# Spreading a weight quantiser over the cycles of an attention stage, and reordering the channel mix behind it

### Which function is being tuned?

```python
x = L0_attn_x                                             # 16 x 512 x 256
x = _layernorm(x + attention(x))
x = _layernorm(x + fp4_linear(silu(fp4_linear(x, w_gate)) * fp4_linear(x, w_up), w_down))
x = _layernorm(x + recurrence(x))
x = _layernorm(x + channel_mix(x))

def fp4_quant_dequant(x):                                 # of weights and activations
    xb = x.reshape(shape[:-1] + (shape[-1] // 16, 16))
    scale = jnp.maximum(jnp.max(jnp.abs(xb), axis=-1, keepdims=True) / 6.0, 1e-12)
    idx = jnp.searchsorted(_MID, jnp.abs(xb / scale))
    return (_GRID[idx] * jnp.sign(xb / scale) * scale).reshape(shape)

def attention(x):
    q, k, v = heads(x @ c_attn_w.T + c_attn_b)
    q_lat, k_lat, v_lat = q @ q2l_w.T + q2l_b, k @ kv2l_w.T + kv2l_b, v @ kv2l_w.T + kv2l_b
    q_lat, k_lat = rotary(q_lat), rotary(k_lat)
    att = softmax(causal((q_lat @ wqk_w.T + wqk_b) @ k_lat.T * 32 ** -0.5))
    return heads_joined((att @ v_lat) @ l2o_w.T + l2o_b) @ cproj_w.T + cproj_b

def channel_mix(x):                                       # x_prev is x one step of time earlier
    r = sigmoid((mu_r * x + (1 - mu_r) * x_prev) @ W_r)
    k = (mu_k * x + (1 - mu_k) * x_prev) @ W_k
    return r * (square(relu(k)) @ W_v)
```

### What does the change do?

1. The set-up block is gone. Its loads are split in two sets, its memsets go ahead of GpSimd's cycles, and its five groups of small matmuls with the VectorE and ScalarE steps between them go behind or into the cycles -4 to -1.
2. The weight quantiser has buffers of its own. Its arithmetic goes over chunks of 528 columns, eight chunks of seven pieces each, one piece at a place of a cycle from batch 1 to batch 10; its 34 transposes and the copies out of PSUM (all on ScalarE now) go into ten cycles of batches 11 to 14.
3. ScalarE, VectorE and GpSimd have their attention queues written out without a loop, and the counter `seen` is gone. ScalarE copies the keys out of PSUM ahead of the queries.
4. In the channel mix TensorE transposes the next tile between the W_k and the W_r matmuls, ScalarE copies that ahead of the gate, and the normalised rows move from VectorE to ScalarE, with two small GpSimd operations for their bias.

```diff
-        scratch = probsT[:].rearrange("p a h k -> p (a h k)")
-        quantiser = WeightQuantiser(nc, kept, scratch, ident, near, sem)
+        quantiser = WeightQuantiser(nc, ctx, kept, ident, sem)
-        with nc.Block() as block:
-            @block.gpsimd
-            def _(pool):
-                nc.gpsimd.memset(V[:, :, :, :, HEAD_DIM:HEAD_DIM + 1], 1.0)
...
+        def straight(step):
+            for i in range(-1, BATCH + 2):
+                step(i, i % 2, i // 2)
...
+                FIRST = ((w_qk16, a["c_attn_wT"].rearrange("(c p) n -> p c n", p=P)), (columns, a["columns"]), (w_lat, a["w_lat"]),
+                         (cos_sin, a["cos_sin"]), (w_qf, a["w_qf"]))
...
+                sp.dma_start(xT[:], a["xT"][0, :, :].rearrange("(c p) t -> p c t", p=P)).then_inc(xT_loaded, 16)
+                for dst, src in FIRST:
+                    sp.dma_start(dst[:], src).then_inc(first_loaded, 16)
+                for dst, src in THEN:
+                    sp.dma_start(dst[:], src).then_inc(loaded, 16)
...
+                        if is_cycle(i, g, 0):
+                            quantiser.load(sp, a)
...
-                            pool.sem_inc(seen, 1)
-                pipelined(pool, step, BATCH, 2, 1, 2)
+                straight(step)
...
                             await_cycles(act, turned_full, 12, i, g - 2, 12)
+                            act.wait_ge(K_full, cyc(1, i, g, 3))
+                            nc.scalar.activation(K[:, (g + 2) % GROUPS, :], far[2], ACT.Identity, bias=kv2l_b[:, 0:1]).then_inc(K_out, 1)
                             act.wait_ge(Q_full, cyc(1, i, g, 3))
                             nc.scalar.activation(Q[:, (g + 2) % GROUPS, :], far[1], ACT.Identity, bias=wqk_b[:, 0:1]).then_inc(Q_out, 1)
-                            act.wait_ge(K_full, cyc(1, i, g, 3))
-                            nc.scalar.activation(K[:, (g + 2) % GROUPS, :], far[2], ACT.Identity, bias=kv2l_b[:, 0:1]).then_inc(K_out, 1)
...
+                        if quantiser.turns_at(i, g) is not None:
+                            quantiser.copy_out(act, quantiser.turns_at(i, g), near[3])
...
+                dve.wait_ge(first_loaded, FIRST_LOADS)
+                nc.vector.tensor_scalar(w_qf[:], w_qf[:], LATENT ** -0.5, None, ALU.mult)
+                nc.vector.tensor_scalar(wqk_b[:], wqk_b[:], LATENT ** -0.5, None, ALU.mult).then_inc(w_ready, 1)
+                dve.wait_ge(loaded, LOADS)
+                nc.vector.tensor_copy(ident_bf[:], ident[:]).then_inc(w_ready, 1)
...
-                    if isinstance(i, int) and i == -1:
-                        for part in range(3):
-                            quantiser.arithmetic(dve, part)
...
+                        for piece in quantiser.pieces_at(i, g, 0):
+                            quantiser.arithmetic(dve, piece)
                         if runs(i, g, 1):
                             for t in range(GROUP):
                                 row_max(i, g + 1, t, 2, far[t], 0)
...
+                        for piece in quantiser.pieces_at(i, g, 1):
+                            quantiser.arithmetic(dve, piece)
                         if runs(i, g, 1):
                             for t in range(GROUP):
                                 row_max(i, g + 1, t, 1, near[t], 0)
...
-                    if isinstance(i, int) and i == -1:
-                        quantiser.arithmetic(dve, 3)
-                        quantiser.copy_out(dve, nc.vector.tensor_copy, 0)
-                pipelined(dve, step, BATCH, 2, 1, 2)
+                straight(step)
...
+                    if quantiser.turns_at(i, g) is not None:
+                        pe.wait_ge(exped, cyc(12, i, g, 4))
+                        quantiser.turn(pe, quantiser.turns_at(i, g), near[3])
...
+                            elif t == 3 and quantiser.turns_at(i, g) is not None:
+                                pe.wait_ge(quantiser.copied, quantiser.turns_at(i, g) + 1)
...
-                    if i == -1:
-                        pe.wait_ge(topped, 4 * GROUP)
-                        quantiser.turn(pe)
+                        if is_cycle(i, g, -4):
+                            pe.wait_ge(loaded, LOADS)
+                            nc.tensor.matmul(near[0][:, 0:P], kv2l_rep[:], l2o_rep[:], start=True, stop=True).then_inc(w_full, 1)
+                        if is_cycle(i, g, -3):
+                            pe.wait_ge(w_ready, 3)
...
@@ class WeightQuantiser @@
+    CHUNK = 33 * BLOCK
+    PIECES = 7
+    FIRST_BATCH = 1
...
+        places = [(b, g, n) for b in range(self.FIRST_BATCH, BATCH) for g in range(GROUPS) for n in range(2) if n == 0 or g > 1]
+        self.pieces = dict(zip(places, range(self.chunks * self.PIECES)))
+        last = places[len(self.pieces) - 1][0]
+        free = [(b, g) for b in range(last + 1, BATCH) for g in (0, 2, 3)]
+        self.turns = dict(zip(free, range(len(self.fills))))
...
+    def turn(self, pe, n, bank):
+        pe.wait_ge(self.done, 10 * self.chunks)
+        for m, (at, width) in enumerate(self.fills[n]):
+            out = self.nc.tensor.transpose(bank[0:width, m * P:(m + 1) * P], self.w[:, at:at + width], self.ident)
+        out.then_inc(self.turned, 1)
...
@@ def channel_mix @@
+                        nc.gpsimd.tensor_tensor(minus[:, s, :], zero[:], mv[:, s, :, 0], ALU.subtract)
                         nc.gpsimd.tensor_tensor(rstd[:, s, :], veps[:, s, :], exponent[:], ALU.pow).then_inc(rstd_ready, 1)
+                        nc.gpsimd.tensor_tensor(centre[:, s, :], minus[:, s, :], rstd[:, s, :], ALU.mult).then_inc(centre_ready, 1)
...
+                            out = nc.scalar.activation(y[:, s, q, :], z[:, s, q, :], ACT.Identity, bias=centre[:, s, q:q + 1], scale=rstd[:, s, q:q + 1])
...
-                            out = nc.vector.tensor_scalar(y[:, s, q, :], z[:, s, q, :], mv[:, s, q, 0:1], rstd[:, s, q:q + 1], ALU.subtract, ALU.mult)
...
                             out.then_inc(k_full, 1)
+                    if exists(i, 1):
+                        pe.wait_ge(x_loaded[(j + 1) % UNROLL], 16 * k + 16 * ((j + 1) // UNROLL + 1))
+                        for c in range(CC):
+                            if later(i, 1, 1):
+                                pe.wait_ge(xT_ready, 2 * i + (c + 1))
+                            for q in range(NT):
+                                out = nc.tensor.transpose(ps_turn[:, c, q * P:(q + 1) * P], x[:, (j + 1) % UNROLL, q, c * P:(c + 1) * P], ident[:])
+                            out.then_inc(turned, 1)
+                    if exists(i, 0):
                         pe.wait_ge(mixed_ready, 4 * i + 4)
```

More of the change, by code:

```diff
@@ L213, in attention @@
+        first_loaded, loaded = sem("first_loaded"), sem("loaded")
+        constants = sem("constants")
+        w_full, w_out, w_ready = sem("w_full"), sem("w_out"), sem("w_ready")
         xtok_loaded, xb_ready = sem("xtok_loaded"), sem("xb_ready")
@@ L223, in attention @@
         topped = sem("topped")
-        seen = sem("seen")
         shift_ready = sem("shift_ready")
@@ L292, in _ @@
             def _(pool):
+                nc.gpsimd.memset(shift[:], 0.0)
+                nc.gpsimd.memset(ones_bf[:], 1.0)
+                nc.gpsimd.memset(V[:, :, :, :, HEAD_DIM:HEAD_DIM + 1], 1.0)
+                nc.gpsimd.memset(V[:, :, :, :, HEAD_DIM + 1:], 0.0)
+                nc.gpsimd.memset(eps[:], LN_EPS)
+                nc.gpsimd.memset(exponent[:], -0.5)
+                nc.gpsimd.memset(zero[:], 0.0).then_inc(constants, 1)
+                pool.wait_ge(constants, 1)
+                pool.wait_ge(first_loaded, FIRST_LOADS)
                 def turn_keys(b, g):
@@ L346, in step @@
                         mine = probsT[:, g % 2, :, :]
+                        if is_cycle(i, g, -2):
+                            act.wait_ge(w_full, 2)
+                            nc.scalar.copy(cv[:].rearrange("p c n -> p (c n)"), near[2]).then_inc(w_out, 1)
+                            act.wait_ge(w_full, 3)
+                            nc.scalar.activation(by[:], near[0][:, 0:CC], ACT.Identity, bias=l2o_b[:, 0:1]).then_inc(w_out, 1)
+                            act.wait_ge(w_out, 2)
+                            nc.scalar.copy(by_all[:], by[:].unsqueeze(2).to_broadcast([P, CC, P])).then_inc(w_out, 1)
                         if g in (0, 1) and exists(i, 1):
@@ L429, in step @@
                 def step(i, j, k):
-                    if isinstance(i, int) and i == -1:
-                        for part in range(3):
-                            quantiser.arithmetic(dve, part)
                     for g in range(GROUPS):
                         ahead = (g + 1) % GROUPS
+                        if is_cycle(i, g, -3):
+                            dve.wait_ge(w_full, 1)
+                            nc.vector.tensor_tensor(bd_v[:], near[0][:, 0:P], blocks[:], ALU.mult).then_inc(w_ready, 1)
+                        if is_cycle(i, g, -1):
+                            dve.wait_ge(w_full, 4)
```

(124 more changed lines are left out.)

93 lines of the change are left out of this document (48 added, 45 removed).

### What does the profiler show before the change?

One profiled execution on the slowest core, in us unless ns is written; L12 is line 12 of the kernel. 1 busy time (PEld: TensorE's weight loads), 2 busy tenths in 40 slices (PEclk: granted clock), 3 DMA queues, 4 the chain that ended last, 5 costly groups with the idle time before them and its releaser, 6 DMA issues. The chain is left out here.

```text
span 2511.9 us, 90126 instructions
## 1 busy us (share of the span) xinstructions
PE 2343.1 (93%) x35328; PEld 1565.5 (62%) x35328; DVE 1643.7 (65%) x4604; ACT 1032.9 (41%) x2638; POOL 1132.3 (45%) x1577
## 2 busy tenths in 40 slices
PE   4799999999999999959999999998999999997996
PEld 2455555555555555536666666666777777775665
DVE  4767767676767677737888888882444444443888
ACT  1355555555555555522222222222444444442221
POOL 1244444444444444426777777772334343431222
PEclk8899999999999999989999999997999999998998
DMA  2001111111111111020000000000100101001222
GB/s 92 27 35 43 44 42 46 40 43 44 43 43 43 43 44 43 35 62 22 30 29 29 29 29 29 29 22 25 34 29 29 33 29 33 29 27 40 76 84 76
DMA packets 91391, 100.96 MB, mean 40 GB/s; under 512 B 8624, under 2 KB 78032, under 8 KB 91216
## 3 DMA queue, kind: packets, MB, share of 16 engines
q1 hardware_dynamic: 91216, 98.67, 12.0%
HBM read 48.31 MB, written 33.55 MB: 33 GB/s over the span
## 5 line engine op out<-in xcount | busy, mean ns | idle before, releaser
L1391 ACT ACTIVATE r_state<-ps_state 128x64 f32<-128x64 f32 x1024 | 229.8, 224 | 335.1 <-PE ps_state L1488 330.1
L1485 PE MATMUL ps_state<-r_state,later_pairs_a 64*64 64x32 f32 x8192 | 341.8, 221 | 21.2 <-ACT r_state L1391 12.7
L1485 PEld LDWEIGHTS ps_state<-r_state,later_pairs_a 64*64 64x64 f32 x8192 | 288.4, 135 | 102.8 <-issue 84.4
L419 DVE CUSTOM_DVE_ANT_0 ps_near<-ps_near,mask 128x512 f32<-128x512 f32 (+1 forms) x512 | 271.0, 589 | 116.7 <-PE ps_near L508 99.8
L1488 PE MATMUL ps_state<-r_state,later_pairs_a 64*64 64x32 f32 x8192 | 341.3, 222 | 0.0
L1488 PEld LDWEIGHTS ps_state<-r_state,later_pairs_a 64*64 64x64 f32 x8192 | 285.2, 135 | 0.0
L419 DVE CUSTOM_DVE_ANT_0 ps_far<-ps_far,mask 128x384 f32<-128x384 f32 (+1 forms) x512 | 198.8, 461 | 118.2 <-PE ps_far L508 118.2
L306 POOL TENSOR_SCALAR_AFFINE_SELECT probsT<-probsT 128x512 f32<-128x512 f32 x256 | 159.7, 637 | 241.7 <-ACT probsT L405 161.6
L297 POOL TENSOR_TENSOR k_sin<-K,cos_sin 128x512 f32<-128x512 f32 x64 | 81.2, 1269 | 272.0 <-ACT K L370 272.0
L1198 PE MATMUL ps_down<-kept_w_downT,f_hT 128*128 128x256 f32 (+1 forms) x768 | 189.0, 388 | 1.9 <-ACT f_hT L1110 1.9
L1105 ACT ACTIVATE f_silu<-ps_gate 128x704 f32<-128x704 f32 x64 | 48.5, 758 | 313.3 <-PE ps_gate L1190 309.7
(11 more groups left out here) (208 smaller groups left out, 5435.7 us busy)
## 6 DMA issues: line engine op xcount, KB each, us to landing
k_swap<-k_sin SPq DMA_DIRECT2D x128, 128.0 KB, 2.1
xT<-in_xT_dram SPq DMA_DIRECT2D x16, 512.0 KB, 3.7
xtok<-in_x_dram SPq DMA_DIRECT2D x16, 512.0 KB, 3.9
x_rows<-x SPq DMA_DIRECT2D x16, 512.0 KB, 2.8
f_x<-x_rows SPq DMA_DIRECT2D x64, 128.0 KB, 2.0
x_rows<-f_x SPq DMA_DIRECT2D x64, 128.0 KB, 1.7
r_x<-x_rows SPq DMA_DIRECT2D x64, 128.0 KB, 2.0
x_rows<-r_x SPq DMA_DIRECT2D x64, 128.0 KB, 1.9
```

Source lines behind the costliest of these rows:

```text
L419: nc.vector.tensor_tensor_reduce(bank[:, at:at + width], bank[:, at:at + width], mask[:, SEQ - width:SEQ], 1.0, -3e38, ALU.add, ALU.max, t ...
L1391: nc.scalar.activation(state[:, j % 2, banks, :, t, 0, :], sums[:, j % 2, banks, :, now], ACT.Tanh).then_inc(state_ready[t], 1)
L1485: nc.tensor.matmul(sums[half(v), j % 2, stays, c, now], A[half(v), 3 * q, c, :], last[half(v), stays, c, :], start=False, stop=True, skip_ ...
```

### How fast was the old version?

| | value |
|---|---|
| median of 3 runs | 2515.47 us (2510.13 to 2516.91) |
| the profiled execution's own time | 2513.65 us |
| its span in the trace | 2511.9 us |
| TensorE matmul (PE) busy | 2343.1 us (93%) |
| VectorE (DVE) busy | 1643.7 us (65%) |
| GpSimd (POOL) busy | 1132.3 us (45%) |
| ScalarE (ACT) busy | 1032.9 us (41%) |
| mean granted TensorE clock | 0.974 of full speed |

### What did the forecast say?

It took VectorE's quantiser to hold up the start and TensorE to be the limit inside the cycles and, after the change, in the channel mix; 42 + 8 - 10 + 17 = 57 us less, 2459 us, between 2441 and 2481.

### What happened to the run time?

New time over old: 0.9631, so faster.

The changed kernel takes 2421.09 us (median, 2419.01 to 2424.81) where the kernel before takes 2514.89 us beside it: a ratio of 0.9631, with a 95% interval of 0.9612 to 0.9650.

The account below looks back on a forecast made before the run.

Parts of the forecast that it names:

- The start: Set-up and first cycles: 14 us at the first pause, 15 at the second, 13 from block and loads; 42 us less.
- the two pauses: TensorE idling 12.65 us for query terms and 13.92 us for the last two quantiser steps; 14 and 15 us back.
- in the steady cycles TensorE hardly waits: Steady attention cycles: TensorE waits only 2.7 us twice in 250 us, once per loop pass on the other engines.
- The loops: Attention queues of the other engines: without loops TensorE's wait per loop pass goes, about 8 us less over attention.
- 2.7 us twice: TensorE's waits in 250 us of steady attention cycles, claimed once per pass of the other engines' loops.
- rival idea that queues without loops make every cycle shorter: Attention cycles, rival in a follow-up's forecast: 64 times 0.35 us on top, 30 to 33 us less; no chance given.
- The quantiser inside the cycles: Attention cycles: pieces fit VectorE's waits at no cost; 34 transposes (5.76 us) and ten copy waits add about 10 us.
- The channel mix: Channel mix: TensorE's 1.30 us wait per tile for VectorE's mixed input vanishes; 15 tiles, some 17 us less.
- The way to a slower end: Attention: queues fed late, pieces delaying row maxima, 1.1 us lost in each of 64 cycles; near 2530 us, slower 0.02.

### Why was the prediction right in direction and fell short in size?

The measured 94 us have three causes of like weight, and a fourth behind them. VectorE's weight quantiser no longer stands ahead of attention (27.7 us when its arithmetic is put back, while the start gained 40.1 in all); ScalarE copies the keys ahead of the queries (24.9 us when done alone, 28.9 when taken back); the channel mix transposes the next tile earlier and has moved the normalised rows to ScalarE (24.7 us between the two traces; 34.2 us when the order alone is taken back); three attention queues have no loop (12.2 us when done alone). Some 6 us go back for the quantiser's work inside the cycles. The forecast of 57 us had the first and the last, undervalued the third, and did not have the second at all: the order of the two copies is the main cause of the miss. Differences of whole runs are good to some 5 us by the intervals of their ratios; those of starts in the traces are single executions.

- **The start (42 us forecast, 40.1 measured).** The forecast said that VectorE's ten steps and the set-up block hold up the first cycles. Right: cycle 0's score matmuls start at 44.65 instead of 84.78 us, and with the arithmetic alone put back at the start the kernel lost 27.7 us; the forecast had 29 for the two pauses, with the 34 transposes in it. Of the rest, 3.2 us go with the order of the copies; the block, the earlier first loads and the transposes are not isolated by a run.
- **The step that failed: "in the steady cycles TensorE hardly waits".** It was read off the table of waits, two waits of together 2.7 us in 250, and the exchange of ScalarE's two copies, of the keys and of the queries, was priced at nothing. But this exchange was worth 24.9 us done alone on the kernel before, and 28.9 us when taken back from the changed one. Each of some 62 cycles lost about 0.4 us: ScalarE copied the queries first, which are finished last, and the keys behind them, so the later copy ended 0.29 us after the score matmuls had begun, and two of the four heads' matmuls, which write into the PSUM banks that the copies empty, wait for them. With keys first, their copy runs while the queries' matmuls end, and both copies are done 0.35 us before the score matmuls start. The wait was in the trace before, but not as idle time: the heads that were free ran first and the others behind them, so sixteen matmuls stood in one row as 1.47 us busy; they stand there as 1.04 us now that all four heads go side by side.
- **The loops (8 us forecast, 12.2 measured alone, between 7 and 14 by the interval of the ratio).** The mechanism was right, a stall once per loop pass. The forecast wrote "2.7 us twice", but 2.7 us is the sum of two waits, and its 8 us fit six times their mean of 1.35. That is TensorE's share alone; the five passages from one loop pass to the next lengthened their cycles by 1.8 to 3.3 us. What the stall consists of the profile does not show. The rival idea that queues without loops make every cycle shorter fell: with them alone, steady cycles stayed at 15.5 and 16.35 us.
- **The quantiser inside the cycles (10 us forecast, about 6 measured).** The pieces of arithmetic were to be free and cost 3.2 us over ten batches. The 34 transposes were counted at 10 us, from their 5.76 us at the start and ten waits; in the cycles of batches 11 to 14 they cost 2.8 us (247.98 us for the four batches, against four times 61.29 us, the mean of a batch without pieces and transposes). The 5.76 us were no price for a busy stretch: they followed 13.92 us in which TensorE stood still, and the granted clock was 0.50 (the lower level, 1.2 GHz) from 78.4 to 81.8 us and 1.00 (2.4 GHz) from 82.3 us on. A transpose began every 0.21 us in the first stretch and every 0.11 us in the second, as in the cycles, where the clock is 1.00.
- **The channel mix (17 us forecast, 24.7 measured).** The mechanism was right: with the transposes ahead of the W_r matmuls (3.46 us) the mixed input is ready in time and TensorE is the limit. The size was short because the recorded wait of 1.18 to 1.30 us is less than the period's loss: it fell by 1.45 us, from 12.66 to 11.21; the W_k group itself is longer behind a wait (3.70 and 3.60 us), and the brackets start at modelled ends. Fifteen periods give 21.8 us, the end another 2.0. With the order taken back alone the period was 12.98 us, with the rows taken back alone 12.02 on average and 12.26 once settled. So the new order by itself gives some 0.4 to 0.6 us of the 1.45, the moved rows by themselves nothing, and the greater part comes only with both.
- **The way to a slower end.** The forecast saw one in written-out queues fed late and pieces that delay the row maxima, 1.1 us in each cycle. Neither showed: the kernel with these queues alone was 12.2 us faster, and the pieces cost 3.2 us over ten batches.

On the ends of matmuls the Trainium skill, "Perfetto Trace Analysis", section "Per-instruction lifecycle", says that the profiler's end of a matmul is estimated from the instruction's size and not observed. No run here shows how far the estimate is off, and the hidden wait does not rest on it: it is read from starts (two heads' matmuls instead of four in the first 0.32 us, and the products with V 0.41 us later).

### What carries over to other kernels?

A full TensorE row and an empty table of waits do not show that TensorE runs at its limit: compare how long the same group of matmuls takes in different places or kernels, count how many of those that can go side by side start together, and compare the start-to-start time of a cycle with the sum of its groups. Where one engine empties several PSUM banks, let it take them in the order in which they are filled, and ask of each which consumer stands next. Work moved off an engine pays only if that engine can use the time: find out first what its next instruction waits for.

### What did the runs show of the hardware?

Some of VectorE's short operations were two to three times as long beside GpSimd. In the changed kernel's attention, three VectorE steps over the same 528 columns, and the two GpSimd products that run beside them:

```profile
356.60 1.28 POOL L264 TENSOR_TENSOR k_sin<-K,cos_sin 128x512 f32<-128x512 f32 x1 [2.11 <-ACT K L343]
357.26 0.91 DVE L906 TENSOR_SCALAR weights_w<-weights_w 128x528 f32<-128x528 f32 x1
357.83 1.49 POOL L265 TENSOR_TENSOR K<-K,cos_sin 128x512 f32<-128x512 f32 x1
358.20 1.40 DVE L908 TENSOR_SCALAR weights_power<-weights_w 128x528 int32<-128x528 int32 x1
359.64 0.43 DVE L910 TENSOR_SCALAR weights_power<-weights_power 128x528 f32<-128x528 f32 x1
```

The first two take 0.91 and 1.40 us, the third, with GpSimd idle, 0.43. It is not the step that makes the difference: of the eight chunks, the five in which the first two steps run beside GpSimd's products have 0.90 to 0.91 and 1.40 us for them, the three in which GpSimd is idle 0.43 and 0.44. The first ends 0.29 us after GpSimd's first product (358.17 and 357.88 us), the second 0.28 us after its second (359.60 and 359.32 us), and that second product itself took 1.49 us where the median is 1.28. In the channel mix the same holds for the scaling of the previous rows, 0.48 us alone and 1.26 beside GpSimd's square. The Trainium skill, "SBUF — State Buffer", section "Who interferes with whom", says that a VectorE instruction in a mode that uses both its port pairs shares one pair with GpSimd: whichever issues first holds it for its whole length, and the other is blocked. The ends seen here agree with that; no run shows in which mode these steps ran. Longer instructions of this kind are one reason, along with the shorter period, why VectorE's busy share in the mix did not fall when work left it.
